# Row scales of an attention layer: GpSimd repeats them for the columns of their heads, and all engines get new orders

## The chip, the cores and the metric

The kernel runs on one core of a Trainium2 chip. The metric is device time in microseconds: the median of several executions. Before the change it is 1619.68 us, the median of three (1619.15 to 1620.67).

The engines are TensorE (PE in the profile; PEld is its weight load), VectorE (DVE), ScalarE (ACT), GpSimd (POOL) and SyncE (SP), which here only issues DMAs.

## The reference

Two layers on 32 graphs of 256 nodes with 512 features. The first is a graph layer with a router and four experts, batch norm per expert and a residual; the second is attention with 16 heads of 32 columns, biased by the adjacency matrix:

```python
h = relu(layernorm(x))
x = x + relu(batchnorm(adj @ (h @ W[top1])))      # top1: one of 4 experts per graph
h = relu(layernorm(x))
q, k, v = (split_heads(h @ W.T) for W in (Wq, Wk, Wv))
a = einsum('bhnd,bhmd->bhnm', q, k) * 512**-0.5 + (adj + adj)
a = where(any(a != 0, axis=-1), a, -inf)
p = softmax(a);  p = where(isnan(p), 0, p)        # an all-zero row gives 0
o = einsum('bhnm,bhmd->bhnd', p, v)
x = x + merge_heads(o) @ Wo.T
```

The kernel divides by the softmax sums late: it multiplies the unnormalised `p @ v` with one scale per row and head, which is 1 / (sum of exponentials) where the row of `a` has a nonzero element, and 0 where it has none. The change is about how these scales are made.

## The kernel before

The first stage (to about 400 us) runs the graph layer and leaves its result in a scratch tensor in HBM. The second stage, `phase_two`, does batch norm's last step, the residual, the second layer norm and the attention, one graph ("batch") per turn of about 37 us. Numbers are kept as a high and a low part, so that most products are three matmuls; many steps therefore come as "high" (ScalarE) and "low" (VectorE or GpSimd).

Each engine has its own program, and the order of its steps is written out by hand in tables: `PE_AT`, `ACT_AT`, `DVE_AT`, `POOL_AT`, `SP_AT` give a place to each named step, and `ACT_EXP`, `ACT_HIGH`, `DVE_ADD`, `DVE_ZERO`, `POOL_SPLIT`, `SP_TURN` to the steps of the 16 heads. A turn is 1600 such units (`FRAME`), from 400 to 2000; a step whose place lies below 400 runs one turn earlier, for the next batch, and one above 2000 a turn later. The places only set the order on each engine. Between engines there are semaphores, and an engine stops at a step whose wait is not met.

The steps, by the names that the tables and the prediction use, for batch b:

- SP: `load` fetches the first layer's result (into y), x and the adjacency matrix of batch b + 2, once the residual x1 of batch b + 1 is done; "transpose 0 to 15" (`SP_TURN`) turn the probabilities of a head by DMA, from prob16 to pt, once split h is done; pt has eight places, so transposes 0, 4, 8 and 12 also wait for the PV step that read these places before (PV2 and PV3 of the batch before, PV0 and PV1); `store0`, `store1` write the result.
- GpSimd: `bn` (lines 814, 819) applies batch norm to y of batch b + 2; `bias` doubles the adjacency matrix; `n0`, `n1` (828, 830) finish the layer norm's scale and shift; `v0`, `v1` (837, 839) split what is left of V in two parts; "split 0 to 15" (848) makes the low part of a head's probabilities; `O0` to `O3` (852) the low part of a quarter of the output.
- ScalarE: `n0`, `n1` (885) normalise; `h0`, `h1`, `qk0` to `qk3`, `v0`, `v1` copy high parts out of PSUM; `W0`, `W1` (904) copy the turned scales out of PSUM; `O0` to `O3` (910); exponentials (917) and high parts of probabilities (925) per head.
- VectorE: `x0`, `x1` residual; `m0`, `m1` (970 to 976) statistics; `h0`, `h1` (980), `qk0` to `qk3` (987, 989), `v0`, `v1` (994) low parts; "add 0 to 15" (1006) add the bias to the scores; "zero 0 to 15" (1014) look for a nonzero element in each row; `I0`, `I1` (1021, 1025) make the row scales of heads 0 to 7 and 8 to 15; `O0` to `O3` (1035) scale the output; `r0`, `r1` (1040) add the last residual.
- TensorE: `y0`, `y1` and `h0`, `h1` (1097) transpose; `qk0a` to `qk3b` (1110) and `v0a` to `v1b` (1126) project; `S0` to `S3` (1140) make the scores of four heads each; `PV0` to `PV3` (1159) multiply four heads' probabilities with V; `R0`, `R1` (1174) transpose the row scales; `p00` to `p11` (1185) are the output projection (first digit: row tile, second: half of the sum).

Before the change `I0` and `I1` are a reciprocal over 128x16 and then one `scalar_tensor_tensor` that masks, multiplies and at once repeats each scale for the 32 columns of its head, so that it writes 128x512; `R0` and `R1` transpose these. TensorE's order in a turn is y0, qk3a, y1, qk3b, PV0, PV1, h0, h1, S3, R0, qk0a, qk0b, v0a, v0b, v1a, S0, v1b, qk1a to qk2b, S1, PV2, PV3, R1, p00, S2, p10, p01, p11; there y, h, qk0 to qk2, v, S0 to S2 belong to the next batch.

Of the kernel before, what the change touches and what calls it, by code (L numbers as in the profile page):

```python
# [28 lines left out]
P = 128  # L29
# [5 lines left out]
HD = D // H  # L35
NT = N // P
# [23 lines left out]
def build(nc, x, adj, adj_t, router_w, router_b, expert_w, gamma, beta, attn_w, out):  # L60
# [553 lines left out]
PE_AT = {"y0": -1132, "y1": -1122, "h0": -915, "h1": -904, "qk0a": -610, "qk0b": -559, "v0a": -558, "v0b": -477,  # L614
# [3 lines left out]
ACT_AT = {"n0": -925, "n1": -691, "h0": -639, "h1": -628, "qk0": -519, "v0": -421, "v1": -229, "qk1": -66, "qk2": 64,  # L618
    "qk3": 627, "W0": 988, "W1": 1764, "O0": 1118, "O1": 1175, "O2": 1779, "O3": 1826}
DVE_AT = {"x0": -1075, "x1": -969, "m0": -1042, "m1": -940, "h0": -792, "h1": -771, "qk0": -588, "v0": -516, "v1":  # L620
    -362, "qk1": -328, "qk2": -170, "qk3": 688, "I0": 734, "I1": 1324, "O0": 891, "O1": 977, "O2": 1724, "O3": 1790,
    "r0": 2034, "r1": 2164}
POOL_AT = {"n0": -1110, "n1": -986, "v0": -631, "v1": -275, "O0": 785, "O1": 883, "O2": 1561, "O3": 1660, "bias":
    1546, "bn": 1247}
SP_AT = {"load": 479, "store0": 1801, "store1": 2153}
ACT_EXP = (-258, -169, 46, 81, 123, 131, 283, 374, 577, 583, 609, 944, 1057, 1132, 1192, 1323)
ACT_HIGH = (-82, -20, 79, 163, 212, 273, 385, 398, 592, 666, 784, 1035, 1066, 1133, 1297, 1364)
DVE_ADD = (-468, -441, -431, -350, -245, -231, -97, -11, 307, 326, 498, 732, 835, 851, 1014, 1015)
DVE_ZERO = (-371, -303, -275, -216, 185, 212, 298, 351, 711, 750, 936, 946, 958, 1069, 1101, 1137)
POOL_SPLIT = (-194, -121, -91, -48, 98, 178, 265, 299, 426, 651, 683, 717, 720, 849, 1169, 1188)  # L630
SP_TURN = (-583, -544, -417, -315, -306, 9, 43, 121, 167, 186, 190, 538, 541, 640, 721, 931)
QK_BANK = (1, 0, 1, 0)
H_BANK = (1, 0)


def phase_two(nc, ctx, hinted, wait_alone, wait_past, x_rows, adj_rows, scratch, out_rows, attn_hi, attn_lo, ident, ident16,
# [166 lines left out]
    def _(pool):  # L803
# [54 lines left out]
        def near(i, u, at):  # L858
            for t in range(NT):
                if at == POOL_AT[f"n{t}"]:  # L860
                    normaliser(i, u, t)
                if at == POOL_AT[f"v{t}"]:
                    split_v(i, u, t)
# [386 lines left out]
```

## Time and profile before

| | |
|---|---|
| median of three runs | 1619.68 us |
| the profiled execution | 1619.39 us, span 1617.6 us |
| busy: TensorE, VectorE, ScalarE, GpSimd | 92%, 82%, 77%, 67% of the span |
| mean granted clock of TensorE | 0.981 |
| the loop of the second stage | about 424 to 1547 us |

The span runs from the first to the last instruction on the core; the rest of the execution's time lies around it. Busy shares are averages over both stages. A line number is a line of the kernel, and in this kernel each step has its own line, so the groups by line can be read as steps. In a timeline each line is a run of like instructions: start, length, engine, line, operation, output and inputs, and, where the engine had stood idle before it, how long and what released it. Lengths of matmuls are modelled, so what follows one is read from the start of the next.

### The profile page before, as it was taken

The page shows a single profiled execution, that of the slowest core. Times are in us where ns is not written, and L with a number is a line of the kernel's source. Part 1 is how long each engine was busy: PE and PEld are TensorE (multiplying, and loading weights), DVE is VectorE, ACT ScalarE, POOL GpSimd, SP SyncE. Part 2 cuts the span into 40 slices and gives each one's busy share as a digit, 9 for nine tenths or more (in the row PEclk, how much of TensorE's full clock was granted, in tenths as well). Part 3 has the DMA queues.
Part 4 walks back from the last instruction along what each step waited for, and adds up shares of the span by engine and source line. Part 5 has one row for each costly group of instructions (what it writes and reads, how often), then busy time and mean ns, then how long its engine had stood idle before and what let it go on. Part 6 is the DMA issues. An engine that isn't in the chain of part 4 may idle for free.

```text
span 1617.6 us, 53791 instructions
## 1 busy us (share of the span) xinstructions
PE 1493.6 (92%) x16642; PEld 1273.2 (79%) x16642; DVE 1327.6 (82%) x4209; ACT 1252.3 (77%) x3633; POOL 1089.8 (67%) x1323
## 2 busy tenths in 40 slices
PE   3999999984899999999999999999999999999985
PEld 3888888874787888888888888888888888888874
DVE  5555555554898999999999999999999999999984
ACT  4555555531888899988999988899888999888974
POOL 3433334423777887787778888887777788888864
PEclk9999999996999999999999999999999999999997
DMA  5444444321787877777777777777777787767766
GB/s 182 143 143 143 136 139 137 134 90 65 138 157 151 163 158 161 163 157 166 170 169 168 160 151 156 163 157 164 159 160 165 174 167 164 161 149 161 163 107 118
DMA packets 599202, 243.98 MB, mean 151 GB/s; under 512 B 545906, under 2 KB 562290, under 8 KB 599154
## 3 DMA queue, kind: packets, MB, share of 16 engines
q1 hardware_dynamic: 599154, 243.38, 66.6%
q8 instruction: 25, 0.41, 0.1%
q14 instruction: 23, 0.19, 0.0%
HBM read 75.52 MB, written 33.55 MB: 67 GB/s over the span
## 4 chain that ended last, share of the span: by engine, by line
PE 32%; DVE 14%; ACT 9%; issue 8%; DMA 3%; SPq 3%; POOL 2%; DVEq 1%; ACTq 0%; POOLq 0%
PE ps_g L1110 16%; PE ps_g L1126 11%; ACT prob L917 5%; DMA pt<-prob 3%; DVE a L1006 3%; ACT prob L925 3%; SPq L775 2%; DVE nonzero L1014 2%; PE ps_s L1140 2%; POOL prob L848 2%; DVE partials L970 2%; DVE x L963 2%; DVE result L1040 1%; PE ps_o L1159 1%; ACT ot_raw L904 1%
## 5 line engine op out<-in xcount | busy, mean ns | idle before, releaser
L848 POOL TENSOR_TENSOR prob<-prob 128x512 f16<-128x512 f32 x512 | 593.1, 1171 | 199.5 <-ACT prob L925 186.4
L917 ACT ACTIVATE prob<-a,least 128x256 f32<-128x256 f32 x1024 | 509.6, 500 | 29.5 <-DVE least L1006 16.9
L1006 DVE CUSTOM_DVE_ANT_0 a<-ps_s,bias 128x256 f32<-128x256 f32 x1024 | 375.7, 418 | 19.9 <-DVE nonzero L1014 7.0
L1110 PE MATMUL ps_g<-h2t,attn_hi 128*128 128x256 f32 x2048 | 339.9, 289 | 6.7 <-DVE h2t L980 3.3
L1014 DVE TENSOR_REDUCE nonzero<-a 128x2 f32<-128x512 f32 x512 | 338.9, 678 | 2.6 <-issue 2.6
L925 ACT ACTIVATE prob<-prob 128x512 f16<-128x512 f32 x512 | 315.5, 622 | 16.5 <-DMA pt<-prob 7.4
L1110 PEld LDWEIGHTS ps_g<-h2t,attn_hi 128*128 128x128 f32 x2048 | 284.5, 191 | 16.2 <-DVE h2t L980 10.2
L1159 PE MATMUL ps_o<-pt,v 128*32 128x256 f16 x6144 | 189.1, 276 | 57.8 <-DMA pt<-prob 57.8
L1159 PEld LDWEIGHTS ps_o<-pt,v 128*32 128x32 bf16 x6144 | 158.6, 98 | 78.6 <-issue 66.5
L1110 PE MATMUL ps_g<-h2t,attn_lo 128*128 128x256 f32 x1024 | 207.5, 285 | 0.0
L917 ACT ACTIVATION_READ_ACCUMULATOR prob<-a,least 128x1 f32 x1024 | 193.6, 189 | 1.5 <-issue 1.5
L1185 PE MATMUL ps_g<-attn_hi,ot 128*128 128x512 f32 x512 | 183.5, 415 | 1.1 <-POOL ot L852 1.1
L1110 PEld LDWEIGHTS ps_g<-h2t,attn_lo 128*128 128x128 f32 x1024 | 159.6, 191 | 0.0
L549 PE MATMUL ps_support<-expert_hi,ht_hl 128*128 x512 | 144.6, 405 | 14.2 <-DVE expert_lo L443 14.2
L1126 PE MATMUL ps_g<-attn_hi,h2t 128*128 128x512 f32 x512 | 153.4, 401 | 0.0
L1140 PE MATMUL ps_s<-k,q 32*128 32x256 f32 x3072 | 126.3, 294 | 4.5 <-DVE least L1006 4.5
L1140 PEld LDWEIGHTS ps_s<-k,q 32*128 32x128 f32 x3072 | 100.1, 184 | 37.5 <-issue 27.3
L476 DVE BATCH_NORM_STATS2 out_moments<-out_t 128x256 f32 (+1 forms) x128 | 45.0, 414 | 100.8 <-ACT out_t L370 100.8
L1185 PEld LDWEIGHTS ps_g<-attn_hi,ot 128*128 128x128 f32 x512 | 96.9, 189 | 36.5 <-POOL ot L852 12.0
L363 ACT ACTIVATE support_hl<-ps_support 128x512 fp32r<-128x512 f32 x64 | 38.3, 598 | 104.4 <-PE ps_support L549 104.4
L549 PEld LDWEIGHTS ps_support<-expert_hi,ht_hl 128*128 128x128 f32 x512 | 92.7, 190 | 32.3 <-issue 14.3
L566 PE MATMUL ps_out<-adj_t_hl,support_hl 128*128 128x256 f32 x768 | 115.3, 294 | 0.5
(108 smaller groups left out, 2636.5 us busy)
## 6 DMA issues: line engine op xcount, KB each, us to landing
x_in<-in_x SPq DMA_DIRECT2D x32, 512.0 KB, 4.3
out_t_scratch<-out_t SPq DMA_DIRECT2D x32, 512.0 KB, 3.0
h<-in_x SPq DMA_DIRECT2D x32, 512.0 KB, 5.4
out_t<-out_t_scratch SPq DMA_DIRECT2D x32, 512.0 KB, 4.2
out<-result SPq DMA_DIRECT2D x64, 256.0 KB, 2.3
adj_t_in<-in_adj_t SPq DMA_DIRECT2D x32, 256.0 KB, 3.2
adj_in<-in_adj SPq DMA_DIRECT2D x32, 256.0 KB, 5.5
pt<-prob SPq DMA_TRANSPOSE x512, 3.3
```

The costliest lines, as they stand in the source:

```text
L549: op = pe.matmul(ps_support[:, t], ht_hl[:, u, s, k, t * P:(t + 1) * P], weights[:, bass.ds(w + k, 1), :].rearrange("p o d -> p (o d)"), s ...
L566: op = pe.matmul(ps_out[:, k], support_hl[:, s, t, k * P:(k + 1) * P], adj_t_hl[:, u, m, t], start=(n == 0 and t == 0), stop=(n == 2 and t ...
L848: pool.tensor_tensor(prob16[:, h % 4, 1], prob[:, h % PROBS], prob16[:, h % 4, 0], ALU.subtract).then_inc(p_lo_ready, 1)
L917: op = act.activation(prob[:, h % PROBS, t], a[:, h % AS, t], ACT.Exp, bias=least[:, h % AS, t:t + 1], scale=-1.0, accum_out=row_sum[:, u, ...
L925: act.activation(prob16[:, h % 4, 0], prob[:, h % PROBS], ACT.Copy).then_inc(p_hi_act, 1)
L1006: op = dve.tensor_tensor_reduce(a[:, h % AS, t], ps_s[:, h % QUAD, t], bias[:, u, t], -1.0, BIG, ALU.add, ALU.min, least[:, h % AS, t:t + 1])
L1014: dve.tensor_reduce(nonzero[:, u, h // HH, :, h % HH], a[:, h % AS], AX_X, ALU.max, apply_absolute_value=True).then_inc(nonzero_ready, 1)
L1110: op = pe.matmul(ps_g[:, QK_BANK[t], w * N:(w + 1) * N], (attn_hi, attn_lo)[s][:, w * KT + k, t * P:(t + 1) * P], h2t[:, m, k], start=((s, ...
L1126: op = pe.matmul(ps_g[:, t], h2t[:, s, k, t * P:(t + 1) * P], (attn_hi, attn_lo)[m][:, 2 * KT + k], start=((s, m) == HILO[0] and k == 0), ...
L1140: op = pe.matmul(ps_s[:, j, t], q[rows, u, s, h // HPT, t * P:(t + 1) * P], k_[rows, u, m, h // HPT], start=(n == 0), stop=(n == 2))
L1159: op = pe.matmul(ps_o[j * HD:(j + 1) * HD, out], v[:, u, m, h, w * HD:(w + 1) * HD], pt[:, h % PT_SLOTS, part, :, m], start=(n == 0), stop ...
L1185: op = pe.matmul(ps_g[:, t], ot[:, s, k, t * P:(t + 1) * P], (attn_hi, attn_lo)[m][:, 3 * KT + k], start=((s, m) == HILO[0] and k == 0), s ...
```

## The change

`I0` and `I1` on VectorE keep the reciprocal and then only mask and multiply, in place, over 128x16. A new step of GpSimd, `repeat_scales` (places `I0` and `I1` in `POOL_AT`), waits for that and copies the scales, each repeated 32 times, into `ot_raw` (128x512). `R0` and `R1` on TensorE wait for GpSimd's step instead of VectorE's; the wait for the low parts of the output, which guards the reuse of `ot_raw`, moves with the writing to GpSimd. All order tables are new.

With the new tables TensorE's order is y0, p01 and p11 (of the batch before), qk3a, y1, qk3b, PV0, PV1, h0, h1, S3, R0, qk0a, qk0b, v0a, v0b, v1a, S0, v1b, qk1a to qk2b, R1, S1, PV2, PV3, p00, p10, S2. Around the new step VectorE's order is add 8, add 9, add 10, r0, zero 7, x0, m0, r1, x1, m1, qk3, add 11, zero 8, I0, zero 9, h0, h1; GpSimd's is split 14, split 15, I1, bias, O1, split 0 to 3, O2, O3, split 4 to 7, v1, n0, n1, split 8, I0, split 9, bn, split 10, split 11, O0, split 12, split 13, v0; SP's is load, transposes 8 to 12, store0, 13, 14, store1, 15, 0 to 7. Before, VectorE had zero 7 ahead of r0 and add 10 behind it, zero 8 ahead of add 11; GpSimd had split 14, split 15, bn, v1, split 0 to 2, bias, split 3, O2, O3, split 4 to 8, n0, n1, split 9 to 12, O0, split 13, O1, v0; and SP had load, transposes 11, 12, store1, 13 to 15, 0 to 10, store0.

```diff
@@ -611,24 +611,24 @@
 
 FRAME = 100 * H
 FIRST = 400
-PE_AT = {"y0": -1132, "y1": -1122, "h0": -915, "h1": -904, "qk0a": -610, "qk0b": -559, "v0a": -558, "v0b": -477,
-    "v1a": -465, "v1b": -233, "qk1a": -137, "qk1b": -120, "qk2a": -107, "qk2b": -103, "qk3a": 469, "qk3b": 601, "p00":
-    1625, "p10": 1827, "p01": 1860, "p11": 1935, "S0": -290, "S1": -101, "S2": 135, "S3": 742, "PV0": 611, "PV1": 677,
-    "PV2": 1516, "PV3": 1550, "R0": 949, "R1": 1618}
-ACT_AT = {"n0": -925, "n1": -691, "h0": -639, "h1": -628, "qk0": -519, "v0": -421, "v1": -229, "qk1": -66, "qk2": 64,
-    "qk3": 627, "W0": 988, "W1": 1764, "O0": 1118, "O1": 1175, "O2": 1779, "O3": 1826}
-DVE_AT = {"x0": -1075, "x1": -969, "m0": -1042, "m1": -940, "h0": -792, "h1": -771, "qk0": -588, "v0": -516, "v1":
-    -362, "qk1": -328, "qk2": -170, "qk3": 688, "I0": 734, "I1": 1324, "O0": 891, "O1": 977, "O2": 1724, "O3": 1790,
-    "r0": 2034, "r1": 2164}
-POOL_AT = {"n0": -1110, "n1": -986, "v0": -631, "v1": -275, "O0": 785, "O1": 883, "O2": 1561, "O3": 1660, "bias":
-    1546, "bn": 1247}
-SP_AT = {"load": 479, "store0": 1801, "store1": 2153}
-ACT_EXP = (-258, -169, 46, 81, 123, 131, 283, 374, 577, 583, 609, 944, 1057, 1132, 1192, 1323)
-ACT_HIGH = (-82, -20, 79, 163, 212, 273, 385, 398, 592, 666, 784, 1035, 1066, 1133, 1297, 1364)
-DVE_ADD = (-468, -441, -431, -350, -245, -231, -97, -11, 307, 326, 498, 732, 835, 851, 1014, 1015)
-DVE_ZERO = (-371, -303, -275, -216, 185, 212, 298, 351, 711, 750, 936, 946, 958, 1069, 1101, 1137)
-POOL_SPLIT = (-194, -121, -91, -48, 98, 178, 265, 299, 426, 651, 683, 717, 720, 849, 1169, 1188)
-SP_TURN = (-583, -544, -417, -315, -306, 9, 43, 121, 167, 186, 190, 538, 541, 640, 721, 931)
+PE_AT = {"y0": -1165, "y1": -1065, "h0": -908, "h1": -892, "qk0a": -623, "qk0b": -614, "v0a": -609, "v0b": -574,
+    "v1a": -532, "v1b": -202, "qk1a": -159, "qk1b": -68, "qk2a": -26, "qk2b": 27, "qk3a": 480, "qk3b": 536, "p00":
+    1804, "p10": 1836, "p01": 2039, "p11": 2060, "S0": -245, "S1": 35, "S2": 396, "S3": 818, "PV0": 626, "PV1": 651,
+    "PV2": 1689, "PV3": 1717, "R0": 858, "R1": 1634}
+ACT_AT = {"n0": -802, "n1": -793, "h0": -728, "h1": -707, "qk0": -565, "v0": -491, "v1": -352, "qk1": -157, "qk2":
+    -118, "qk3": 703, "W0": 956, "W1": 1589, "O0": 999, "O1": 1138, "O2": 1822, "O3": 1892}
+DVE_AT = {"x0": -1008, "x1": -989, "m0": -1007, "m1": -970, "h0": -875, "h1": -866, "qk0": -756, "v0": -605, "v1":
+    -406, "qk1": -313, "qk2": -69, "qk3": 639, "I0": 701, "I1": 1285, "O0": 754, "O1": 878, "O2": 1688, "O3": 1763,
+    "r0": 2075, "r1": 2194}
+POOL_AT = {"n0": -1138, "n1": -943, "v0": -591, "v1": 418, "O0": 899, "O1": 1396, "O2": 1560, "O3": 1730, "bias":
+    1290, "bn": 789, "I0": 681, "I1": 1265}
+SP_AT = {"load": 522, "store0": 2372, "store1": 2560}
+ACT_EXP = (-311, -215, -136, -17, 16, 203, 318, 339, 397, 614, 702, 834, 1001, 1087, 1162, 1224)
+ACT_HIGH = (-145, -116, 6, 17, 300, 332, 349, 484, 678, 796, 1015, 1045, 1061, 1133, 1165, 1303)
+DVE_ADD = (-562, -548, -366, -362, -157, -117, -80, 152, 323, 332, 442, 669, 748, 807, 958, 988)
+DVE_ZERO = (-339, -250, -200, -165, -5, 233, 262, 590, 686, 709, 776, 838, 915, 1020, 1056, 1161)
+POOL_SPLIT = (-184, -75, -70, -54, 230, 268, 356, 390, 666, 735, 836, 845, 913, 959, 1151, 1245)
+SP_TURN = (-495, -429, -281, -263, -69, -29, 55, 291, 544, 586, 609, 744, 761, 791, 853, 1027)
 QK_BANK = (1, 0, 1, 0)
 H_BANK = (1, 0)
 
@@ -709,6 +709,7 @@
     pv_in_psum = sem("pv_in_psum")
     row_inv_ready = sem("row_inv_ready")
     row_scale_ready = sem("row_scale_ready")
+    scale_repeated = sem("scale_repeated")
     scale_in_psum = sem("scale_in_psum")
     scale_copied = sem("scale_copied")
     ot_raw_ready = sem("ot_raw_ready")
@@ -847,6 +848,14 @@
             wait_alone(pool, p_hi_act, g + 1)
             pool.tensor_tensor(prob16[:, h % 4, 1], prob[:, h % PROBS], prob16[:, h % 4, 0], ALU.subtract).then_inc(p_lo_ready, 1)
 
+        def repeat_scales(i, u, half):
+
+            n = 2 * (2 * i + u) + half
+            wait_past(pool, ot_lo_ready, 2 * (n - 1))
+            wait_alone(pool, row_scale_ready, n + 1)
+            pool.tensor_copy(ot_raw[:, half].rearrange("p (t h d) -> p t h d", t=NT, h=HH),
+                             row_inv[:, half].unsqueeze(3).to_broadcast([P, NT, HH, HD])).then_inc(scale_repeated, 1)
+
         def ot_low(i, u, c):
             wait_alone(pool, ot_hi_ready, KT * (2 * i + u) + c + 1)
             pool.tensor_tensor(ot[:, 1, c], ot_raw[:, c // 2, c % 2 * N:c % 2 * N + N], ot[:, 0, c].bitcast(F32),
@@ -861,6 +870,9 @@
                     normaliser(i, u, t)
                 if at == POOL_AT[f"v{t}"]:
                     split_v(i, u, t)
+            for half in range(2):
+                if at == POOL_AT[f"I{half}"]:
+                    repeat_scales(i, u, half)
             for c in range(KT):
                 if at == POOL_AT[f"O{c}"]:
                     ot_low(i, u, c)
@@ -1017,14 +1029,12 @@
         def row_scales(i, u, half):
 
             n = 2 * (2 * i + u) + half
+            wait_past(dve, scale_repeated, n - 1)
             dve.wait_ge(exp_ready, HH * (n + 1))
             dve.reciprocal(row_inv[:, half], row_sum[:, u, half]).then_inc(row_inv_ready, 1)
             dve.wait_ge(nonzero_ready, HH * (n + 1))
-            wait_past(dve, ot_lo_ready, 2 * (n - 1))
             dve.wait_ge(row_inv_ready, n + 1)
-            dve.scalar_tensor_tensor(out=ot_raw[:, half].rearrange("p (t h d) -> p t h d", t=NT, h=HH),
-                                     in0=nonzero[:, u, half].unsqueeze(3).to_broadcast([P, NT, HH, HD]), scalar=0.0,
-                                     in1=row_inv[:, half].unsqueeze(3).to_broadcast([P, NT, HH, HD]),
+            dve.scalar_tensor_tensor(out=row_inv[:, half], in0=nonzero[:, u, half], scalar=0.0, in1=row_inv[:, half],
                                      op0=ALU.is_gt, op1=ALU.mult).then_inc(row_scale_ready, 1)
 
         def ot_scaled(i, u, c):
@@ -1167,7 +1177,7 @@
                 pe.wait_ge(x1_ready, NT * (2 * i + u + (1 if last else 2)))
             else:
                 wait_past(pe, scale_copied, n)
-            pe.wait_ge(row_scale_ready, n + 1)
+            pe.wait_ge(scale_repeated, n + 1)
             for c in range(2):
                 for t in range(NT):
                     a0 = (t * HH + c * QUAD) * HD
```

## Rows read from the trace of the kernel before

**Rows 1.** The page, busy us (share of the span) and instructions of each engine.

```profile
PE 1493.6 (92%) x16642; PEld 1273.2 (79%) x16642; DVE 1327.6 (82%) x4209; ACT 1252.3 (77%) x3633; POOL 1089.8 (67%) x1323
```

**Rows 2.** Timeline, TensorE: start us, us, engine, line, op, out<-in [idle before <-releaser].

```profile
577.81 1.09 PE L1097 MATMUL ps_g<-ident,h 128*128 128x128 f32 x8
...
1508.84 1.09 PE L1097 MATMUL ps_g<-ident,h 128*128 128x128 f32 x8
```

**Rows 3.** Waits, 450 to 1590 us: who waited for whom: us, times, longest.

```profile
PE ps_o L1159 <- DMA pt<-prob: 45.9, 31, 2.6
```

**Rows 4.** Timeline, TensorE, one turn.

```profile
838.42 1.09 PE L1097 MATMUL ps_g<-ident,h 128*128 128x128 f32 x8
...
841.16 0.75 PE L1110 MATMUL ps_g<-h2t,attn_hi 128*128 128x256 f32 x4
...
856.62 0.98 PE L1140 MATMUL ps_s<-k,q 32*128 32x256 f32 x24
857.53 2.80 PE L1159 MATMUL ps_o<-pt,v 128*32 128x256 f16 x96
860.26 0.65 PE L1174 MATMUL ps_r<-ident,ot_raw 128*128 128x128 f32 x4
860.67 0.48 PE L1185 MATMUL ps_g<-attn_hi,ot 128*128 128x512 f32 x1
...
862.25 0.98 PE L1140 MATMUL ps_s<-k,q 32*128 32x256 f32 x24
863.16 0.50 PE L1185 MATMUL ps_g<-attn_hi,ot 128*128 128x512 f32 x1
...
874.25 1.50 PE L1159 MATMUL ps_o<-pt,v 128*32 128x256 f16 x48 [1.34 <-DMA pt<-prob]
875.68 0.55 PE L1097 MATMUL ps_g<-ident,h 128*128 128x128 f32 x3
```

**Rows 5.** Timeline, VectorE, I1 and the stretch to I0.

```profile
818.49 0.24 DVE L1021 RECIPROCAL row_inv<-row_sum 128x16 f32<-128x16 f32 x1
...
819.72 0.67 DVE L1014 TENSOR_REDUCE nonzero<-a 128x2 f32<-128x512 f32 x1
...
827.76 0.41 DVE L1006 CUSTOM_DVE_ANT_0 a<-ps_s,bias 128x256 f32<-128x256 f32 x1
...
835.93 0.14 DVE L976 TENSOR_SCALAR ln_tmp<-moments 128x1 f32<-128x1 f32 x1
...
837.95 0.25 DVE L1021 RECIPROCAL row_inv<-row_sum 128x16 f32<-128x16 f32 x1
838.31 1.60 DVE L1025 SCALAR_TENSOR_TENSOR ot_raw<-nonzero,row_inv 128x512 f32<-128x512 f32 x1
839.84 0.68 DVE L1014 TENSOR_REDUCE nonzero<-a 128x2 f32<-128x512 f32 x1
```

**Rows 6.** Timeline, GpSimd: batch norm, splits 4 to 7, n1, splits 9, 10.

```profile
816.52 2.17 POOL L819 TENSOR_SCALAR out_t<-out_t,scale_shift 128x256 f32<-128x256 f32 x4 [0.38 <-POOL scale_shift L814]
...
828.05 4.62 POOL L848 TENSOR_TENSOR prob<-prob 128x512 f16<-128x512 f32 x4
...
836.25 0.55 POOL L828 TENSOR_TENSOR ln_scale<-ln_tmp,neg_half 128x1 f32<-128x1 f32 x1 [0.80 <-DVE ln_tmp L976]
...
837.07 2.29 POOL L848 TENSOR_TENSOR prob<-prob 128x512 f16<-128x512 f32 x2
```

**Rows 7.** Timeline, ScalarE, n1.

```profile
837.11 0.82 ACT L885 ACTIVATE h<-x,ln_shift,ln_scale 128x512 f32<-128x512 f32 x1 [0.28 <-POOL ln_shift L830]
```

**Rows 8.** Tile pt, 826 to 842 us: transposes, from issue to landing.

```profile
DMA to landing us min/median/max: 3.1/3.3/3.4
```

**Rows 9.** The page, DMA issues: out<-in, queue, count, KB each, median us to landing.

```profile
h<-in_x SPq DMA_DIRECT2D x32, 512.0 KB, 5.4
```

**Rows 10.** Line 1025, VectorE: duration ns min/median/max, first and last start.

```profile
L1025 DVE SCALAR_TENSOR_TENSOR ot_raw<-nonzero,row_inv x64: 692/1053/1717, 423.7 to 1598.7; 128x512 f32<-128x512 f32 x64
```

**Rows 11.** Groups by line, GpSimd: count | busy us, mean ns | idle before.

```profile
L837 POOL CAST v<-out_t 128x512 bf16<-128x512 f32 x64 | 39.0, 609 | 15.1 <-DVE out_t L994 15.1
```

## The prediction

> **What bounds the kernel now.** I read the page's busy shares first: TensorE is busy 92% of the span, more than any other engine [rows 1]. So the question is not which engine has too much work, but where TensorE still waits. The second stage is a loop with one batch per turn. The burst of transposes h0, h1 marks a turn: from its start at 577.81 to its start at 1508.84 lie 25 turns [rows 2], so a turn takes 931.03 / 25 = 37.24 us.
>
> Next the table of waits, for TensorE alone: nearly all of its idle time in the loop is one wait, 45.9 us in 31 pieces, for the transposed probabilities that PV1 reads [rows 3]. Then one turn of TensorE, in order of time [rows 4]; I count from the start of qk0a (841.16). PV1 sits 1.34 us waiting and starts at 874.25, 33.1 after qk0a; h0 and h1 follow at 875.68 (34.5). From h0 to qk0a it is 841.16 - 838.42 = 2.74 us, while what TensorE does there is 1.09 (h0, h1), 0.91 (S3, as S2 takes from 862.25 to 863.16) and 0.41 (R0, as R1 from 860.26 to 860.67): 2.41. So about 0.3 more is lost in front of qk0a, which waits for VectorE's low part of h. Without both waits a turn would be 37.26 - 1.34 - 0.33 = 35.6: the floor that TensorE's own work sets.
>
> Two chains come to h0 almost together. One is GpSimd, transposes, PV1: the splits 4 to 7 run as one block from 828.05 to 832.67 [rows 6], a transpose lands 3.3 after its issue [rows 8], and PV1 starts 4.3 after split 7. The other is VectorE's: add 8 starts at 827.76 and the second statistics step m1 ends at 835.93 + 0.14 = 836.07, without a pause [rows 5]; GpSimd's n1 runs from 836.25 to 837.07 [rows 6], ScalarE's n1 from 837.11 to 837.93 [rows 7]. So with PV1 out of the way h0 could start about 838.1, only 0.3 to 0.4 before it does. That second chain is what I expect to be left.
>
> **The change, part by part.** *VectorE, I0 and I1.* Now: reciprocal at 837.95, scalar_tensor_tensor over 128x512 at 838.31, next work at 839.84, so I0 costs 1.89; I1 from 818.49 to 819.72 costs 1.23 [rows 5]. After: the reciprocal and the 0.11 behind it stay (0.36), and the second instruction has 16 columns. No row shows it. The nearest are the tensor_scalar over one column (0.14) and the reciprocal over 16 columns (0.25) [rows 5]; I take 0.2. I0 becomes 0.55 (-1.34) and I1 0.55 (-0.68): VectorE has 2.0 us less per turn.
>
> *GpSimd, two copies of 128x512 with each input value repeated 32 times.* Not in the trace. Nearest is the CAST of the same size, one input read, 0.61; the split, two inputs, takes 4.62 / 4 = 1.16 [rows 6, 11]. I take 0.61 and keep 1.2, and more than that as a rival, since no row reads one value many times. What hides it: R0 waits for the first copy and R1 for the second. I1 stood 818.49 - 803.9 = 14.6 after qk0a (803.9 is 841.16 less a turn); in the new order it comes before qk1's low part and zero 1, but behind one more zero search, so I put the end of its short second instruction at about 14.2, and at 15.2 if nothing is gained by its place. The copy then ends near 14.9. TensorE comes to R1 after qk2b, 856.62 - 841.16 = 15.46 after qk0a [rows 4]. So a copy of up to 1.2 us costs nothing; at the late bound R1 would wait 0.4.
>
> *GpSimd's order.* From the way to split 7 the batch-norm step goes (four scalings 2.17, and 0.38 of pause ahead of them [rows 6]) and the split of V's second half (a CAST and a subtraction, 0.61 + 1.16); the copy (0.61) and O1 (half the size of a split, so some 0.6) come in. That is 3 us less, so split 7 should end no later than now, 832.67 - 803.9 = 28.8 after qk0a, even with more waits on ScalarE. V's second half is split right behind it (1.8), ending near 30.6 at the latest, about when PV0 is due; up to a microsecond there is covered, as h0 is not ready anyway (below). The batch-norm step, now behind split 9, waits for data that SP loads in the same turn once x1 is done (30.8 by the list below); they land 5.4 later [rows 9], at 36.7 with the second load's issue, and split 9 ends near there. If they come 1.5 us late, GpSimd's pause ahead of I1 absorbs it (the splits up to 15 end near 12.5, I1 at 14.2).
>
> *SP's order.* The load of the next batch but one stands ahead of transpose 8, and the two stores after transposes 12 and 14. Transpose 8 waits for PV0 in any case, and its consumer PV2 comes some 20 us later, so I cost this at nothing. If a load took SP's queue two microseconds longer, transposes 8 to 11 would still be in time.
>
> *TensorE's order.* The set is the same. R1 moves ahead of S1, y0 ahead of p01 and p11, and S2 moves behind p10. The last is what matters. VectorE's add 8 needs S2. After: from qk0a, 15.46 to the end of qk2b, R1 0.41, S1 0.91, PV2 and PV3 2.73, p00 1.58, p10 as much, S2 0.91: S2 ends at 23.6 [rows 4]. Now it ends at 863.16 - 841.16 = 22.0, and VectorE, late from its long I1, gets to add 8 at 827.76 - 803.9 = 23.9. After, VectorE will be early and will stand waiting for S2: 23.6 and a handoff of 0.3 (836.07 to 836.25 is 0.18; I round up) gives 23.9 again. So the time won in I1 turns into a pause of VectorE.
>
> From there the list to m1 holds the same pieces in another order (adds 8 to 10, zero 7, r0, x0, m0, r1, x1, m1): 836.07 - 827.76 = 8.31. n1 on GpSimd and ScalarE and the handoff to TensorE: 837.93 - 836.07 + 0.18 = 2.04. So h0 starts at 23.9 + 8.31 + 2.04 = 34.2, against 34.5 now. TensorE itself, without any wait, would be there at 33.2: 23.6, then what lies from 863.16 to 875.68 without the 1.34 of waiting and without one projection piece of 1.58, 9.6. After h0 come 2.41 to the next qk0a, if VectorE's h0 is no longer late. It is not: m1 ends at 32.2; now 839.84 - 836.07 = 3.77 later I0 is done, after the change 2.43, and 841.16 - 839.84 = 1.32 after that the low part of h is there: 35.95. So the turn is 34.2 + 2.4 = 36.6 us.
>
> *The sum.* 37.24 - 36.6 = 0.64 us per turn, over the 30 turns between the first batch's h0 and the last: 19 us. The first stage is not touched; the run-in and the last batch I leave as they are. The profiled execution took 1619.39 (span 1617.6); the median of the three timed runs is 1619.68, so nothing is added for that: 1600.
>
> *One rule weighed.* The long scalar_tensor_tensor took from 0.69 to 1.72 [rows 10], and the 1.60 at 838.31 lay over splits 9 and 10, which ran from 837.07 to 839.36 [rows 5, 6]. The Trainium skill ("SBUF — State Buffer", Who interferes with whom) says that a VectorE instruction with two SBUF inputs contends with a GpSimd instruction that reads SBUF, and that the one that comes second waits until the other has finished. These rows agree with it (839.36 plus half a microsecond is the end of the 1.60). That speaks against the change, as the 16-column instruction still has two SBUF inputs: by that rule it can be held for what is left of a split, however short it is itself. This is the third rival below.
>
> **Rivals.** (1) *TensorE's floor.* If VectorE's list from add 8 to m1 gets shorter than 8.3, or the handoffs are quicker, h0 is not waited for: 35.6 per turn, 1.64 x 30 = 49 less: 1570. For it: every other engine has time to spare then. Against: the list holds the same pieces, with no long instruction that goes.
>
> (2) *The transposes stay late.* Transpose 0 reuses what PV2 reads, and PV2 now comes 0.41 later because R1 is ahead of it; split 4 still stands behind O2 and O3, which need PV3. If PV1 starts at 33.1 as now, h0 is at 34.55 and the turn 36.95: 1611; if 0.4 later, 37.35 and 1623. For it: this is the wait that ends last now. Against: 3 us of GpSimd's work leave the way to split 7.
>
> (3) *The short instruction in I0 is held by split 8.* A whole split, 1.16, against 36.6 - 35.95 = 0.65 of room: turn 37.1, time 1615. Against: by the sum split 8 starts behind n1 (33.2) and ends at 34.4, just as that instruction comes, and GpSimd then waits for it.
>
> (4) *Slower: the repeating copy is long.* Place: R1 on TensorE, at 15.46. The copy may take 15.46 - 14.3 = 1.2 for nothing; each microsecond beyond moves R1, S1, PV2 and S2, and with them the turn. The gain of 0.64 is used up at 1.8. With 2.5 us the turn is 36.6 + 1.3 = 37.9: +21 us, 1640. For it: no row reads one value 32 times over, and GpSimd's price per instruction varies with its kind. Against: the CAST of the same size at 0.61.
>
> **How the numbers follow.** Forecast (1590 to 1609) 0.45; rival 1 0.12; rival 2 0.20; rival 3 0.08; rival 4 0.15. A change of 0.2% (3.2 us) is about what measurements of this kernel can tell. Faster: 0.45 + 0.12 + 0.05 of rival 3 + 0.09 of rival 2 = 0.71. Within 0.2%: 0.03 + 0.10 = 0.13. Slower: 0.15 + 0.01 = 0.16. The range reaches into rival 1 down to 1572 and over all of rivals 2 and 3 up to 1626, where a copy of about 2 us would end; some 0.06 and 0.13 are left out.
>
> **What would show it.** In the profile after: the copies near 0.6 us; I0 and I1 short; the wait of PV1 gone from TensorE's waits and in its place one of h0's transposes for ScalarE's h, about 1 us per turn; VectorE waiting for S2 in front of add 8; turns of 36.6. Wrong would be: PV1 still waiting for its transposes (rival 2), qk0a waiting for VectorE (rival 3), R1 waiting for GpSimd (rival 4), or no wait left on TensorE (rival 1).

## The result, and the profile after

The median is 1591.12 us (1589.59 to 1595.08, six runs) against 1620.02 for the kernel before, run beside it: ratio 0.9829, 95% interval 0.9816 to 0.9841, so 28.9 us by the medians, or 1.7% by the ratio. The two longest of the six (1594.68 and 1595.08) ran at a mean granted clock of TensorE of 0.982, the four others at 0.984. The profiled execution took 1589.76 us, its span 1588.0 (before 1619.39 and 1617.6), so the profile shows the same gain: 29.6 us of span.

The page's busy line of the kernel after; [rows 1] is the same line of before.

```profile
PE 1475.4 (93%) x16642; PEld 1271.4 (80%) x16642; DVE 1266.9 (80%) x4209; ACT 1229.2 (77%) x3633; POOL 1118.7 (70%) x1387
```

VectorE lost 61 us of work and GpSimd gained 29, but busy sums do not show what the turn waits for. What counts is the turn itself. The kernel after, timeline of TensorE, h0 at the first and the last of 25 turns, which answers to [rows 2]:

```profile
570.65 1.07 PE L1107 MATMUL ps_g<-ident,h 128*128 128x128 f32 x8 [0.33 <-ACT h L897]
...
1482.68 1.06 PE L1107 MATMUL ps_g<-ident,h 128*128 128x128 f32 x8 [0.33 <-ACT h L897]
```

(1482.68 - 570.65) / 25 = 36.48 us, where it was 37.24. The waits of the kernel after, 440 to 1560 us (who waited for whom: us, times, longest), against [rows 3]:

```profile
DVE a L1018 <- PE ps_s L1150: 40.3, 61, 0.7
...
PE ps_o L1169 <- POOL v L840: 27.1, 31, 1.9
PE ps_g L1107 <- ACT h L897: 7.4, 26, 0.3
...
PE ps_o L1169 <- DMA pt<-prob: 1.9, 2, 1.0
PE ps_r L1184 <- POOL ot_raw L856: 0.2, 1, 0.2
```

PV's wait for the transposed probabilities, 45.9 us in 31 pieces before, is down to 1.9 in two. The new copies hardly ever hold R0 or R1 (0.2 us in all). TensorE now waits 0.9 per turn for the split of V's second half, and 0.3 for the normalised h.

One turn of the kernel after, against [rows 4 to 7]; qk0a of this turn starts at 791.88, the next at 828.35. Timeline of TensorE:

```profile
791.88 0.72 PE L1120 MATMUL ps_g<-h2t,attn_hi 128*128 128x256 f32 x4
...
807.25 0.60 PE L1184 MATMUL ps_r<-ident,ot_raw 128*128 128x128 f32 x4
...
814.42 0.98 PE L1150 MATMUL ps_s<-k,q 32*128 32x256 f32 x24
815.34 0.66 PE L1093 MATMUL ps_r<-ident,out_t 128*128 128x128 f32 x4
...
822.89 2.81 PE L1169 MATMUL ps_o<-pt,v 128*32 128x256 f16 x96 [0.81 <-POOL v L840]
826.03 1.06 PE L1107 MATMUL ps_g<-ident,h 128*128 128x128 f32 x8 [0.34 <-ACT h L897]
...
828.35 0.72 PE L1120 MATMUL ps_g<-h2t,attn_hi 128*128 128x256 f32 x4
```

S2 ends at 815.34, 23.46 after qk0a; PV0 and PV1 run as one block; h0 starts at 34.15, and qk0a follows it by 2.32 without a wait (2.74 before). Timeline of VectorE, same turn: add 8, the last instruction of m1, and I0.

```profile
815.71 0.42 DVE L1018 CUSTOM_DVE_ANT_0 a<-ps_s,bias 128x256 f32<-128x256 f32 x1 [0.69 <-PE ps_s L1150]
...
823.89 0.14 DVE L988 TENSOR_SCALAR ln_tmp<-moments 128x1 f32<-128x1 f32 x1
...
825.92 0.24 DVE L1034 RECIPROCAL row_inv<-row_sum 128x16 f32<-128x16 f32 x1
826.27 0.17 DVE L1037 SCALAR_TENSOR_TENSOR row_inv<-nonzero,row_inv 128x16 f32<-128x16 f32 x1
826.38 0.69 DVE L1026 TENSOR_REDUCE nonzero<-a 128x2 f32<-128x512 f32 x1
```

VectorE stands 0.69 us waiting for S2, starts add 8 at 23.83 and ends m1 at 824.03, 32.15 after qk0a. I0 takes 0.46 instead of 1.89. Timeline of GpSimd, same turn:

```profile
806.09 0.61 POOL L856 COPY ot_raw<-row_inv 128x512 f32<-128x512 f32 x1 [0.82 <-DVE row_inv L1037]
...
815.22 1.17 POOL L849 TENSOR_TENSOR prob<-prob 128x512 f16<-128x512 f32 x1
...
819.57 1.17 POOL L849 TENSOR_TENSOR prob<-prob 128x512 f16<-128x512 f32 x1 [0.34 <-ACT prob L937]
820.68 0.61 POOL L838 CAST v<-out_t 128x512 bf16<-128x512 f32 x1
821.38 1.16 POOL L840 TENSOR_TENSOR v<-out_t,v 128x512 bf16<-128x512 f32 x1
...
824.22 0.55 POOL L829 TENSOR_TENSOR ln_scale<-ln_tmp,neg_half 128x1 f32<-128x1 f32 x1 [0.90 <-DVE ln_tmp L988]
...
825.03 1.16 POOL L849 TENSOR_TENSOR prob<-prob 128x512 f16<-128x512 f32 x1
826.60 0.61 POOL L856 COPY ot_raw<-row_inv 128x512 f32<-128x512 f32 x1 [0.41 <-DVE row_inv L1037]
```

The second copy (for R1) runs from 14.21 to 14.82; split 4 starts at 23.34 (815.22), split 7 ends at 28.86, V's subtraction at 30.66. Split 8 (825.03) ends before the short instruction of I0 starts, so nothing holds it.

Where the 29.6 us of span came from, cut at the same marks in both timelines (h0 bursts; last column: from the h0 that ends the 25 turns to the end):

| | start to first h0 | next 5 turns | 25 steady turns | rest |
|---|---|---|---|---|
| before | 386.39 | 191.42 | 931.03 | 108.76 |
| after | 385.41 | 185.24 | 912.03 | 105.32 |
| difference | -0.98 | -6.18 | -19.00 | -3.44 |

### The profile page after: what moved, and what is told of

It is laid out like the page before. It is cut to its first block and busy times, and to the rows that moved or that the text cites. A ratio compares the mean times of both kernels' runs of the same rounds, so it can differ in the third digit from the quotient of the medians.

```text
span 1588.0 us, 53967 instructions
## 1 busy us (share of the span) xinstructions
PE 1475.4 (93%) x16642; PEld 1271.4 (80%) x16642; DVE 1266.9 (80%) x4209; ACT 1229.2 (77%) x3633; POOL 1118.7 (70%) x1387
## 3 DMA queue, kind: packets, MB, share of 16 engines
q1 hardware_dynamic: 599154, 243.38, 67.9%
## 5 line engine op out<-in xcount | busy, mean ns | idle before, releaser
L1169 PE MATMUL ps_o<-pt,v 128*32 128x256 f16 x6144 | 181.8, 274 | 31.3 <-POOL v L840 28.6
L1195 PE MATMUL ps_g<-attn_hi,ot 128*128 128x512 f32 x512 | 177.5, 408 | 0.0
L549 PEld LDWEIGHTS ps_support<-expert_hi,ht_hl 128*128 128x128 f32 x512 | 92.1, 189 | 32.2 <-issue 14.5
```

The costliest lines, as they stand in the source:

```text
L549: op = pe.matmul(ps_support[:, t], ht_hl[:, u, s, k, t * P:(t + 1) * P], weights[:, bass.ds(w + k, 1), :].rearrange("p o d -> p (o d)"), s ...
L1169: op = pe.matmul(ps_o[j * HD:(j + 1) * HD, out], v[:, u, m, h, w * HD:(w + 1) * HD], pt[:, h % PT_SLOTS, part, :, m], start=(n == 0), stop ...
L1195: op = pe.matmul(ps_g[:, t], ot[:, s, k, t * P:(t + 1) * P], (attn_hi, attn_lo)[m][:, 3 * KT + k], start=((s, m) == HILO[0] and k == 0), s ...
```

## The experiments

My theory at this point: the loop is now S2, add 8, m1, n1, h0; PV1's wait went because less of GpSimd's work stands ahead of split 7, and the short I0 frees qk0a. (For split 7 the rows say otherwise; see the two halves.) The rivals were that the new orders alone do it, that the short instruction alone does it, or that TensorE's own wait at PV0 sets the turn. Every kernel was timed beside the kernel before, which gave 1619.22 to 1620.53; the ratios are to that. "m1" and "h0" are the end and the start counted from qk0a in one turn (the next turn differs by up to 0.2); a turn is the mean of the 25 steady ones.

| kernel | median us | ratio, 95% interval | turn | m1 ends | h0 starts |
|---|---|---|---|---|---|
| before | 1620.02 | | 37.24 | 32.17 | 34.52 |
| after | 1591.12 | 0.9829 (0.9816 to 0.9841) | 36.48 | 32.15 | 34.15 |
| e1 work moved, old orders | 1617.05 | 0.9978 (0.9968 to 0.9989) | 37.10 | 32.46 | 34.76 |
| e2 orders alone | 1616.97 | 0.9979 (0.9969 to 0.9989) | 37.32 | 32.17 | 34.17 |
| e3 V's split early | 1607.02 | 0.9922 (0.9905 to 0.9938) | 36.86 | 32.48 | 34.48 |
| e4 S2 early | 1600.91 | 0.9886 (0.9870 to 0.9903) | 36.77 | 32.53 | 34.53 |
| e5 zero 7 behind m1 | 1586.71 | 0.9790 (0.9773 to 0.9806) | 36.26 | 31.87 | 33.87 |
| e6 e5, V's split early | 1592.79 | 0.9836 (0.9819 to 0.9852) | 36.48 | 32.09 | 34.09 |
| e7 e6, S2 and add 7 early | 1589.69 | 0.9815 (0.9798 to 0.9831) | 36.37 | 31.90 | 33.90 |
| e8 copy three times | 1657.80 | 1.0233 (1.0216 to 1.0250) | 38.59 | 33.38 | 35.38 |
| e9 e5, high 7 early | 1586.41 | 0.9788 (0.9771 to 0.9804) | 36.25 | 31.89 | 33.89 |
| e10 e9, PV0 waits in two steps | 1589.50 | 0.9814 (0.9798 to 0.9831) | 36.26 | 31.88 | 33.88 |

**The two halves of the change.** e1 moves the work but keeps every old order table; GpSimd's new steps are put where the old tables leave them room.

```diff
+POOL_AT = {"n0": -1110, "n1": -986, "v0": -631, "v1": -275, "O0": 785, "O1": 883, "O2": 1561, "O3": 1660, "bias":
+    1546, "bn": 1247, "I0": 700, "I1": 1400}
...
```

> Only the work moves: VectorE's short mask and GpSimd's repeating copy as in the changed kernel, but all orders of the kernel before; the copies stand behind split 10 (first half) and ahead of split 0 (second half). My theory: the turn of the kernel before ends with PV1's wait for its transposes, and GpSimd is busy without a pause from V's first split to split 7, so the second copy (0.61) pushes split 7, PV1 and h0 by about 0.6, while qk0a no longer waits 0.33 for VectorE: turn 37.24 + 0.6 - 0.3 = 37.5, time about 1620 to 1632, no gain or slower. Rival (VectorE's load is the bound, its 2.0 us less is what gained): turn 36.5, about 1592.

e2 takes the new orders and lets VectorE repeat the scales itself, as before.

```diff
-    1290, "bn": 789, "I0": 681, "I1": 1265}
+    1290, "bn": 789}
...
-            dve.scalar_tensor_tensor(out=row_inv[:, half], in0=nonzero[:, u, half], scalar=0.0, in1=row_inv[:, half],
+            dve.scalar_tensor_tensor(out=ot_raw[:, half].rearrange("p (t h d) -> p t h d", t=NT, h=HH),
...
-            pe.wait_ge(scale_repeated, n + 1)
+            pe.wait_ge(row_scale_ready, n + 1)
```

> Only the orders change: all new orders, but VectorE repeats the scales itself in one 128x512 instruction as before, and GpSimd has no copies. My theory: in I1 the longer instruction (+0.7) is covered by VectorE's wait of 0.69 ahead of add 8; in I0 (+1.3) it makes the low part of h late: 0.32 of VectorE's pause ahead of it and 0.35 of slack to qk0a are room, so qk0a starts about 0.7 later: turn 37.1 to 37.2, time about 1612 to 1618. Rival (the new orders are the whole gain): turn 36.5, about 1591.

Each gains 3 us, both together 29. The two tables of waits say why: each half removes one of two waits and leaves the other. TensorE's waits in e1, 440 to 1560 us:

```profile
PE ps_o L1169 <- DMA pt<-prob: 42.0, 30, 2.6
```

and in e2:

```profile
PE ps_o L1159 <- POOL v L839: 30.0, 30, 2.0
PE ps_g L1110 <- DVE h2t L980: 12.6, 27, 0.5
```

With the old orders PV1 still waits 1.4 us per turn for its transposes, so VectorE's free time buys only 0.14 us per turn. With the new orders PV1 no longer waits and h0 starts at 34.17, but VectorE's long I0 now makes qk0a late: from h0 to qk0a it is 3.13 in e2, 2.72 before and 2.32 after (means of the 25 turns; the 0.47 per wait in the table counts from the modelled end of R0, and so is too small), and the turn is no shorter. The time expected for e2 was right, 1612 to 1618; but its steady turn (37.32) is a little longer than before, and what it gained in the profiled execution lies in the first turns. The expectation for e1, slower than or equal to before, missed by a little: the second copy pushed the splits 4 to 7 back only 0.2 us, because V's subtraction, no longer beside the long instruction, ran faster in it (mean 1169 ns in e1, 1330 before). Below, e1's groups by form and before's (count | busy us, mean ns | idle before).

```profile
L840 POOL TENSOR_TENSOR v<-out_t,v 128x512 bf16<-128x512 f32 x61 | 71.3, 1169 | 5.0
```

```profile
L839 POOL TENSOR_TENSOR v<-out_t,v 128x512 bf16<-128x512 f32 x60 | 79.8, 1330 | 5.0
```

What the new orders did for PV1 is not an earlier split 7. Counted from qk0a (803.83 before, 791.88 after), split 7 ends at 28.84 before and at 28.86 after. PV1 reads four transposes, which SyncE issues one behind the other. Timeline of SyncE, the first and the last of the four, before and then after:

```profile
829.32 1.23 SPq L775 DMA_TRANSPOSE pt<-prob  x1
...
833.59 1.23 SPq L775 DMA_TRANSPOSE pt<-prob  x1
```

```profile
816.49 1.23 SPq L776 DMA_TRANSPOSE pt<-prob  x1
...
820.84 1.23 SPq L776 DMA_TRANSPOSE pt<-prob  x1
```

Before, the four splits came as one block, 1.15 apart, and the four issues 1.42 apart, from 25.49 to 29.76: the last was issued 0.9 after split 7 had ended, and landed at 33.03. After, they go from 24.61 to 28.96, 0.1 behind split 7, and the last lands at 32.10. So before, it was split 4, at the head of this queue, that set PV1. e9 below bears this out: split 7 ends 0.35 earlier there than in e5 (28.51 for 28.86), and its transpose lands at 32.08 in both. Split 4 itself ends 0.9 earlier after the change (24.51 for 25.39), and two things come together there: GpSimd is through with split 3 0.9 earlier, and VectorE's O2 starts 1.0 earlier, as R1 now stands ahead of S1 and the scales are copied (W1) in time. Before, O2 stood waiting for them:

```profile
825.31 0.42 DVE L1035 TENSOR_TENSOR ot_raw<-ps_o,ot_raw 128x256 f32<-128x256 f32 x1 [0.63 <-ACT ot_raw L904]
```

That wait is 17.8 us in all before and 0.1 after (440 to 1560 us). No run separates the two; in e8, where R1 comes 1.1 later, O2 waits for W1 again (24.6 us) and split 4 ends 1.1 later. Behind split 4 the lead is lost again: splits 5, 6 and 7 wait 0.16, 0.34 and 0.34 for ScalarE's high parts.

e1 also shows what the third rival feared. There two splits run as one block while I0 comes. e1, timeline of GpSimd, and then of VectorE:

```profile
834.02 2.29 POOL L849 TENSOR_TENSOR prob<-prob 128x512 f16<-128x512 f32 x2
```

```profile
835.26 1.08 DVE L1037 SCALAR_TENSOR_TENSOR row_inv<-nonzero,row_inv 128x16 f32<-128x16 f32 x1
```

The splits end at 836.31, the short instruction at 836.34: 1.08 us for 16 columns that take 0.17 in the kernel after. Over all 64 of them, the view of that line in e1 and in the kernel after (duration ns min/median/max):

```profile
L1037 DVE SCALAR_TENSOR_TENSOR row_inv<-nonzero,row_inv x64: 176/443/1177, 424.2 to 1592.6; 128x16 f32<-128x16 f32 x64
```

```profile
L1037 DVE SCALAR_TENSOR_TENSOR row_inv<-nonzero,row_inv x64: 174/176/269, 422.2 to 1570.9; 128x16 f32<-128x16 f32 x64
```

In the kernel after GpSimd's I0 stands directly behind split 8, and GpSimd waits (0.41 at 826.60) while the instruction runs. That this place is part of the gain is argued, not shown: e2, where I0 was 1.4 longer, had qk0a 0.8 late, but no run puts the copy elsewhere in the new orders, and in e1 the held instruction did not make qk0a late (2.35 from h0 to qk0a). By the rule of the Trainium skill ("SBUF — State Buffer", Who interferes with whom), of a VectorE instruction with two SBUF inputs and a GpSimd instruction that reads SBUF the later one waits until the other has finished; e1's rows agree with it.

**The price of the copy.** e8 makes each copy three times, one behind the other.

```diff
+            for again in range(3):
+                if again:
+                    wait_alone(pool, copied_again, 2 * n + again)
...
+                                 ).then_inc(scale_repeated if again == 2 else copied_again, 1)
```

> The changed kernel with GpSimd's repeating copy made three times in a row, each waiting for the one before: about 2.0 us in place of 0.6 at each of the two places. My theory, the fourth rival of the prediction with its price: R1 would start at 15.37 after qk0a, the second copy ends near 16.2, R1 waits 0.9; R0 also waits, 0.7 to 0.8: turn 37.9 to 38.2, time 1634 to 1645, slower than the kernel before. Rival (GpSimd's pauses swallow it): turn 36.5 to 36.8, 1591 to 1600.

It came out slower than before, as expected, and by more. The waits of e8, 440 to 1560 us:

```profile
PE ps_r L1189 <- POOL ot_raw L860: 53.6, 57, 1.6
```

A copy now takes 2.2 us, from 811.16 to 813.33 in one turn, and TensorE waits for it at R1 (1.00) and again at R0 (0.91): 53.6 us in 57 pieces, two per turn. The turn is 2.11 longer than in the kernel after, for 1.56 more per copy. The fourth rival had counted R1 alone; R0 costs as much.

**What sets the turn now.** e3 moves V's second split ahead of split 15, so that PV0 can't wait for it.

```diff
-POOL_AT = {"n0": -1138, "n1": -943, "v0": -591, "v1": 418, "O0": 899, "O1": 1396, "O2": 1560, "O3": 1730, "bias":
+POOL_AT = {"n0": -1138, "n1": -943, "v0": -591, "v1": -400, "O0": 899, "O1": 1396, "O2": 1560, "O3": 1730, "bias":
```

> The changed kernel, with the split of V's second half on GpSimd moved from behind split 7 to between split 14 and split 15, where GpSimd now has 1.2 us of pauses. PV0 then no longer waits 0.8 for it. My theory: h0 waits for the normalised rows, which come from VectorE's list from add 8 to m1; the 0.8 moves into h0's wait (0.3 becomes 1.1) and the turn stays at 36.48, time within 3 us of the changed kernel (1591). Rival (PV0's wait is the bound): turn 35.7, about 1567.

The expectation (the turn as in the kernel after) missed, and so did its rival (35.7): PV0's wait went and the kernel became 16 us slower than the kernel after. The second copy starts 0.8 us later (14.99 for 14.21) and R1 0.3; S2 and add 8 follow, m1 ends 0.33 later, h0 starts 0.33 later, and PV1 waits 0.7 for its transposes where PV0 had waited. Less idle time at the place where the table shows most of it, and a longer turn: that idle time had been covered.

e4 brings S2 forward, ahead of p10, so that add 8 doesn't wait.

```diff
-    1804, "p10": 1836, "p01": 2039, "p11": 2060, "S0": -245, "S1": 35, "S2": 396, "S3": 818, "PV0": 626, "PV1": 651,
+    1804, "p10": 1836, "p01": 2039, "p11": 2060, "S0": -245, "S1": 35, "S2": 220, "S3": 818, "PV0": 626, "PV1": 651,
```

> The changed kernel, with S2 on TensorE back between p00 and p10. Add 8 then waits no longer for S2: VectorE starts it 0.69 earlier. My theory: the list to m1 comes 0.45 to 0.69 earlier, so h0's own wait (0.3) goes; what is left is PV0's wait for V's split, which is not touched: turn 36.48 - 0.3 = 36.15, time about 1580 to 1583. Rival (S2 does not matter, PV0's wait alone is the bound): turn 36.48, about 1591.

It missed: 10 us slower than the kernel after instead of some 9 faster. S2 itself now waits 0.54 for add 7, whose scores' place it needs, and p01 comes later. e4, timeline of VectorE:

```profile
820.38 0.69 DVE L1050 TENSOR_TENSOR result<-ps_g,x 128x512 f32<-128x512 f32 x1 [1.08 <-PE ps_g L1195]
```

r0 stands 1.08 us for p01, in the middle of the same list, and m1 ends at 32.53. The wait in front of add 8 was not free to take: behind it lies another for p01.

e5 instead takes a piece out of VectorE's list: zero 7 goes behind m1.

```diff
-DVE_ZERO = (-339, -250, -200, -165, -5, 233, 262, 590, 686, 709, 776, 838, 915, 1020, 1056, 1161)
+DVE_ZERO = (-339, -250, -200, -165, -5, 233, 262, 635, 686, 709, 776, 838, 915, 1020, 1056, 1161)
```

> The changed kernel, with VectorE's zero 7 moved from between r0 and x0 to behind m1: 0.6 less in the list from add 8 to m1, nothing else touched. My theory, h0 waits for that list: h0's own wait of 0.3 goes and only PV0's wait of 0.8 for V's split is left: turn 36.15, time about 1580 to 1583. Rival (the list is not the bound, PV0's wait is): turn 36.48, about 1591.

The sign was right, the size was not: 0.6 us of work goes, but m1 ends only 0.28 earlier, in part because x0 now follows r0 directly and waits 0.22 for it: x0 overwrites the rows that r0 reads. It beats both kernels: its interval lies below that of the kernel after.

e6 and e7 put more on top of e5: V's second split ahead of split 0 and the bias step earlier; then S2 early together with add 7.

```diff
+POOL_AT = {"n0": -1138, "n1": -943, "v0": -591, "v1": -310, "O0": 899, "O1": 1396, "O2": 1560, "O3": 1730, "bias":
+    1100, "bn": 789, "I0": 681, "I1": 1265}
...
-DVE_ADD = (-562, -548, -366, -362, -157, -117, -80, 152, 323, 332, 442, 669, 748, 807, 958, 988)
+DVE_ADD = (-562, -548, -366, -362, -157, -117, -80, 80, 323, 332, 442, 669, 748, 807, 958, 988)
```

> As the run with zero 7 behind m1, and on GpSimd the doubling of the adjacency moves up behind V's first split (into a pause) and V's second split takes its place ahead of O1, so that PV0 no longer waits for it and the copy for R1 is not pushed back. My theory: both chains to h0 are shorter, VectorE's list now sets h0 at 33.55 after qk0a: turn 35.9, time about 1572 to 1576. Rival (GpSimd's way to split 7 is pushed back by V's split, so PV1 waits for its transposes): turn 36.3 or more, about 1585 and up.

> As the run before in this list, and S2 back between p00 and p10 with add 7 ahead of O2 on VectorE, so that S2 does not wait for add 7 as it did. My theory: add 8 no longer waits for S2, the list ends another 0.3 to 0.45 earlier (r0 still needs p01), and TensorE has nearly no wait left: turn 35.5 to 35.7, time about 1562 to 1568. Rival (another wait takes their place, S2 for add 7 or PV1 for its transposes): turn 35.9 or more, 1573 and up.

Both missed, by at least 17 and 22 us, and fell into the ranges of their rivals. In e6 add 8 waits 0.90 for an exponential of ScalarE in place of S2, and PV1 for its transposes again (0.36 in the turn read); in e7 S2 ends early, but r0 waits 0.75 for p01 and the list ends no sooner than in e5.

e9 and e10 ask about the wait at PV0 once more, from e5's order. e9 lets ScalarE make the high part of head 7 ahead of exponential 8, so that split 7 and V's split come sooner; e10 also lets PV0 start on the half of V that is split already.

```diff
-ACT_HIGH = (-145, -116, 6, 17, 300, 332, 349, 484, 678, 796, 1015, 1045, 1061, 1133, 1165, 1303)
+ACT_HIGH = (-145, -116, 6, 17, 300, 332, 349, 390, 678, 796, 1015, 1045, 1061, 1133, 1165, 1303)
```

```diff
-                pe.wait_ge(v3_ready, NT * (b + 1))
+                pe.wait_ge(v3_ready, NT * b + 1)
...
-            terms = [(part, m, w) for part in range(2) for m in range(NT) for w in range(3)]
+            terms = [(part, m, w) for m in range(NT) for part in range(2) for w in range(3)]
...
+                if c == 0 and n == len(terms) // 2:
+                    pe.wait_ge(v3_ready, NT * (b + 1))
```

> The run with zero 7 behind m1, and on ScalarE the high part of head 7's probabilities moved ahead of the exponential of head 8, one place earlier. There PV0 alone still waited (0.8 per turn) for V's second split, which stands behind split 7, and split 7 waits 0.34 for that high part. My theory: split 7, V's split and PV0 come 0.34 earlier and h0 with them: turn 36.25 - 0.35 = 35.9, time about 1575 to 1580. Rival (exponential 8, half a microsecond later, or VectorE's list takes the place): turn 36.2 or more, 1584 and up.

> As the run before in this list, and PV0 waits only for the first half of V's rows at its start and for the second half in its middle (its twelve terms go row tile by row tile). My theory: PV0's wait goes, but PV1's transposes land 0.3 to 0.5 after PV0's end then, and VectorE's list sets h0 near 33.55 after qk0a, so little more is won: turn 35.7 to 35.9, time 1569 to 1580. Rival (PV0's wait was all that was left): turn 35.4, about 1560.

Both expectations promised more than came; e9 came out as its rival. PV0 starts at 31.0 in e5, at 30.66 in e9 and at 30.14 in e10, and h0 at 33.87, 33.89, 33.88. TensorE's timeline of e10, PV0 and PV1 of the next turn, shows where the half microsecond went:

```profile
856.76 1.49 PE L1171 MATMUL ps_o<-pt,v 128*32 128x256 f16 x48
858.76 1.50 PE L1171 MATMUL ps_o<-pt,v 128*32 128x256 f16 x48 [0.51 <-DMA pt<-prob]
```

PV1 waits for its transposes instead, and it costs as little as the wait at PV0 did: e9 and e10 are not faster than e5. e9 has the lowest median of all, but its interval is nearly e5's; e5 and e9 beat the kernel after and the kernel before.

Read down the table's last two columns. In the kernel after and in e2 to e6 and e8 to e10, h0 starts 1.99 to 2.00 us after m1 in each of the 25 turns, over a spread of m1 from 31.87 to 33.38. In before (2.2 to 2.6), in e1 (2.2 to 2.5) and in every second turn of e7 (up to 2.45; the table has the other one) PV1 ends last instead. Elsewhere this is the chain that sets h0: VectorE's list to m1, then n1 on GpSimd and ScalarE. What lies on TensorE between S2 and h0 does not, as e9 and e10 show; and e4, e5, e6 and e7 show what fences the list: S2 and add 7 in front of add 8, p01 in front of r0, r0 in front of x0. Each time one was removed the next came up; the shortest turn is 36.25.

## Why the prediction was right, and where it was not

*The chain of a turn, from S2 on.* Right, and within 0.14 us at each step. Forecast and measured, counted from qk0a: S2's end 23.6 and 23.46; add 8 23.9 and 23.83; m1 32.2 and 32.15; h0 34.2 and 34.15; from h0 to qk0a 2.4 and 2.32; turn 36.6 and 36.48. The chain through m1 was there already (32.17 before, 32.17 in e2 with h0 at 34.17), and PV1 had hidden it.

*PV1's way to h0.* That PV1's wait would go came true by a way that the prediction did not have, and so by luck. It read PV1 as starting 4.3 after split 7, and had 3 us of GpSimd's work leave the way to split 7. But split 7 ended where it had (28.84 and 28.86), and 4.3 after it PV1 stays at 33.1, which is its own rival 2. What moved was the start of the queue of transposes, split 4, 0.9 earlier, and with it PV1 to 32.31. R1's new place, which the prediction counts as a cost alone (0.41 on PV2), may have a share in that; no run moves it by itself.

*The copy.* Right in price and cover: 0.61 forecast, 0.61 measured (groups by form of the kernel after, below), and R1 was not held. e8 bears out the break-even side but not its price: the second place, R0, was left out of the fourth rival.

```profile
L856 POOL COPY ot_raw<-row_inv 128x512 f32<-128x512 f32 x62 | 37.9, 611 | 40.0 <-DVE row_inv L1037 34.3 <-issue 5.7
```

*The short instruction.* 0.2 forecast, 0.176 measured (the median above). The third rival, that a split holds it, did not happen here, for the reason given against it; e1 shows that it does in another order.

*The wait that takes PV1's place.* The place was wrong. To be seen was a wait of about 1 us at h0 for ScalarE's h; it is 0.3 there and 0.8 to 0.9 at PV0 for V's split. The split's end was forecast well (30.6; 30.66), but TensorE was at PV0 at 30.2, earlier than the prediction had it due. The argument that time lost there is covered stands, and e9 and e10 show it.

*"The run-in and the last batch I leave as they are."* This is the term of the sum that was mis-sized, and most of the 9 us between 1600 and 1591. The sum had 0.64 x 30 = 19 us, 16 of it in the 25 steady turns and 3.2 in five more. By the cuts above the steady turns gave 19.0 (0.76 each, as a turn is 36.48 and not 36.6), 3 more than forecast; what lies outside them gave 10.6, 7.4 more than forecast.

One part is a miscount: between 32 batches lie 31 turns, not 30. The turn left out gave 1.2 (38.59 to 37.39).

The five first turns gave 6.2. TensorE's waits in them sum to 20.1 before and 16.9 after: PV1's for its transposes fell from 9.9 to 1.5, and PV0's for V's split came in with 6.0. So 3.2 are waits. Some 1.7 more hang on the clock in the profiled execution of before: near the end of its third turn, right behind a wait of PV1 of 2.55, the granted clock was 0.50, the lower of its two levels (1.2 GHz of 2.4), from 500.4 to 503.8. The view of stretches (us, TensorE busy, granted clock, DMA share, GB/s):

```profile
500.00:505.00 5.00, 4.87 (x80) 0.66 0.75 169
```

At 0.66, 5 us do the work of 3.3. In the kernel after the same stretch ran at 1.00, and no such fall stands in the first five turns of any other kernel here. The remaining 1.3 I have not taken apart. Against before, e1's five turns took 2.6 less (188.87) and e2's 3.9 less (187.57); over the 25 steady ones e1, whose profiled execution is its shortest (1611.71), gained 3.6 and e2 lost 2.0.

The 1.0 ahead of the first h0 and the 2.2 behind the last are not shown to come from the change. The first stage is the same in all twelve kernels and takes 385.41 to 387.19 there. Behind the last h0 the kernel after took 67.9 at a mean granted clock of 0.89, before 70.2 at 0.85, and e10 72.0 at 0.86. With the 1.7 of the clock, 4.9 of the 7.4 may belong to these two executions alone.

*Rivals 1 and 2.* TensorE's floor (35.6) was not reached by any kernel; the best is 36.25. PV1 staying late is what e1 does, and there the time is 1617, within 1611 to 1623. The range as a whole, 1572 to 1626, holds the time before as well, so that the steps tell more than its being met.

Still open: how the list to m1 gets shorter than in e5. Moving r0 and p01 together, or x0 away from r0, was not tried.

## What to carry to other kernels

Moving work off a busy engine pays only with the orders that use the freed time: here each half alone gave 3 us and both 29. Each half removed one of two waits (0.3 at h0 by the orders, 0.4 in front of qk0a by the short instruction) and gave it back at the other (0.4 and 0.2). To find the chain that sets a loop, make several variants and look for two marks that keep their distance (m1 and h0, 2.0 us), rather than for the longest wait: TensorE's longest here, at PV0, cost nothing. Where several transfers are issued one behind the other, look at the first as well as the last: the queue of transposes, and not the last split, had held PV1. And sum the turns outside the steady loop separately; 10 of the 29 us lay there, and part of that is the scatter of one execution.

## What the hardware showed that was not expected

A GpSimd copy that reads each value 32 times takes as long (611 ns) as a CAST of the same size that reads each once (609 ns, [rows 11]). VectorE and GpSimd lengthen each other, both ways, and a short instruction pays in full: V's subtraction fell from 1330 to 1169 ns when the long instruction left VectorE, and a VectorE instruction of 0.17 us took 1.08 when it came into a running split. SyncE is busy for 1.24 us with a DMA transpose and issues the next of a queue 1.42 behind it (medians), slower than GpSimd makes the splits (1.17).
